# Evictions of the first spans moved from VectorE to ScalarE, small weights converted first, values of two steps issued together

### What is the reference?

```python
xn = _layernorm(x)
a = xn
a = a + global_latent_attn(rmsnorm(a, norm1_w), g_wq, g_kv_down, g_k_up, g_v_up, g_wo)
a = a + local_gqa_attn(rmsnorm(a, norm2_w), l_wq, l_wk, l_wv, l_wo)
h = qat_lora_linear(xn, W_fc, b_fc, A_fc, B_fc)
h = qat_lora_linear(gelu(h), W_proj, b_proj, A_proj, B_proj)
out = x + a * silu(h)
# in the attention, 16 heads of 64, 4 for keys and values:
q, k = qk_norm(rope(q)), qk_norm(rope(k))
probs = softmax(where(mask, q @ k.T / 8, -1e30))
o = (probs @ v) @ wo
```

### What was edited?

ScalarE instead of VectorE takes out of PSUM the pieces of span 0 (queries, keys and values, their turned forms), the queries of span 1 and the turned rows of chunks 4 to 11. ScalarE converts all eight slices of the query weight, VectorE the three small weights, ahead of the rope table; a semaphore of their own lets the first latent matmuls go without the query weight. The sines move behind the first two query pieces. Chunks 2 and 3 of the normalised rows get buffers of their own. In each pair of heads, the values of an even step that isn't the last get the tick of the step after it.

```diff
+IN_PAIR = [_i for _c in range(16) for _p in range(8) for _i in range(STEPS[_c] // 8)]
 for _n, _s in enumerate(STEP):
-    _t = TICK[_n] + LAG[PACE[_s[0]]]
+    _t = TICK[_n if IN_PAIR[_n] % 2 or _s[5] else _n + 1] + LAG[PACE[_s[0]]]
     if _n > 0:
         _t = max(_t, V_TICK[-1] + (HOLD[PACE[_s[0]]] if _s[4] else 0))
     while len(VALUES.get(_t, [])) >= 2:
         _t += 1
...
 W1_TICK = DONE[("xt", 0, 3)] + 1
+for _k in range(11):
+    at("ACT" if _k < 8 else "DVE", W1_TICK, "w1", _k)
 at("DVE", W1_TICK, "table", 0)
-for _k in range(11):
-    at("ACT" if _k < 4 else "DVE", W1_TICK, "w1", _k)
 for _k in range(2):
-    at("ACT", W1_TICK, "sines", _k)
+    at("ACT", DONE[("q", 0, 0, 1)] + 1, "sines", _k)
...
+def by_scalar(pc):
+    kind, u = pc[:2]
+    if kind == "xt":
+        return u == 0 and 4 <= pc[2] < 12
+    return kind in ("lat", "cor") or (kind == "q" and u < 2) or (kind in ("kv", "qt", "kt") and u == 0)
...
 for pc in SLOT:
     _d = DONE[pc]
+    if by_scalar(pc):
+        at("ACT", _d + 1, *pc)
...
     elif pc[0] in ("q", "qt", "kt", "lt", "sc1", "sc2"):
-        at("DVE", _d + 1, *pc)
+        if not by_scalar(pc):
+            at("DVE", _d + 1, *pc)
...
+    xt_more = [take(1024) for _ in range(2)]
...
+    def normed(m):
+        return xt_more[m - 2] if m in (2, 3) else xt[m % 2]
...
-                t.wait_ge(w1_set, 11)
+                t.wait_ge(kvw_set, 3)
...
+                if u == 0:
+                    t.wait_ge(w1_set, 8)
...
+            elif kind in ("q", "kv"):
...
+                s_.wait_ge(fl_ps[b], fcount(pc) + 1)
+                s_.wait_ge(r1_set, m + 1)
+                if kind == "q":
+                    if n >= 2:
+                        s_.wait_ge(nrm_set, n - 1)
+                    s_.activation(qk[n % 2][:, 512 * arg[2]:512 * (arg[2] + 1)], src, AF.Copy,
+                                  scale=rcol).then_inc(fl_ev[b], 1)
+                else:
+                    if arg[1] == 0:
+                        for j in range(2):
+                            s_.wait_ge(xn_st[j], 32)
+                    s_.activation(qk[n % 2][:, 1024:1280], src[:, 0:256], AF.Copy, scale=rcol)
+                    s_.activation(vb[0][:, c], src[:, 256:512].rearrange("p (a x) -> p a x", a=2), AF.Copy,
+                                  scale=rcol).then_inc(fl_ev[b], 1)
+            elif kind == "xt":
...
+                s_.activation(turned_in(pc), psbf[:, c0:c0 + 1024].rearrange("p (k q) -> p k q", k=8),
+                              AF.Copy).then_inc(fl_ev[b], 1)
+            elif kind in ("qt", "kt"):
...
+                    s_.activation(q1f[0][:, :, 128 * t_:128 * (t_ + 1)],
+                                  ps16[:, c0:c0 + 1024].rearrange("p (a q) -> p a q", a=8), AF.Copy).then_inc(fl_ev[b], 1)
...
+                    s_.activation(k1f[0][:, :, 128 * t_:128 * (t_ + 1)],
+                                  ps16[:, c0:c0 + 256].rearrange("p (a q) -> p a q", a=2), AF.Copy).then_inc(fl_ev[b], 1)
...
-                if m >= 2:
+                if m >= 4:
                     v.wait_ge(xn_st[m % 2], 16 * (m // 2))
...
-                v.tensor_scalar(xt[m % 2], chunk(m)[0], st[:, 1:2], st[:, 4:5], ALU.add, ALU.mult).then_inc(xn_set, 1)
+                v.tensor_scalar(normed(m), chunk(m)[0], st[:, 1:2], st[:, 4:5], ALU.add, ALU.mult).then_inc(xn_set, 1)
```

More of the change, by code:

```diff
@@ L329 @@
     at("SP", X_TICK[_u], "x_turn", _u)
+def by_scalar(pc):
[3 more added lines that the diff above has]
+    return kind in ("lat", "cor") or (kind == "q" and u < 2) or (kind in ("kv", "qt", "kt") and u == 0)
 for pc in SLOT:
     _d = DONE[pc]
+    if by_scalar(pc):
+        at("ACT", _d + 1, *pc)
     if pc[0] in ("lat", "cor"):
-        at("ACT", _d + 1, *pc)
+        pass
     elif pc[0] in ("q", "qt", "kt", "lt", "sc1", "sc2"):
-        at("DVE", _d + 1, *pc)
+        if not by_scalar(pc):
+            at("DVE", _d + 1, *pc)
     elif pc[0] in ("xt", "st"):
-        at("DVE", _d + 1, *pc)
+        if not by_scalar(pc):
+            at("DVE", _d + 1, *pc)
         at("SP", _d + 2, "turn_store", *pc)
     elif pc[0] == "kv":
-        at("DVE", _d + 1, *pc)
+        if not by_scalar(pc):
+            at("DVE", _d + 1, *pc)
         at("DVE", _d + 1, "norm_a", *pc[1:])
@@ L448, in build_program @@
     wo = take(8192, dims=(8, 1024))
+    x_off = top[0]
     vb = [take(4096, dims=(16, 2, 128))]
@@ L491, in build_program @@
     st_d, st_k, st_v = take(4096, F32, dims=(8, 256)), take(1024, F32, dims=(2, 256)), take(1024, F32, dims=(2, 256))
+    top[0] = x_off
+    xt_more = [take(1024) for _ in range(2)]
     top[0] = A0
@@ L530, in build_program @@
     dve_seq, act_seq, pool_seq = sem("dve_seq"), sem("act_seq"), sem("pool_seq")
-    w1_in, w1_set, wo1_in, wo2_in = sems("w1_in", 3), sem("w1_set"), sem("wo1_in"), sem("wo2_in")
+    w1_in, w1_set, kvw_set, wo1_in, wo2_in = sems("w1_in", 3), sem("w1_set"), sem("kvw_set"), sem("wo1_in"), sem("wo2_in")
     w2_in, w2_set, w2_st, wq2_in = sem("w2_in"), sem("w2_set"), sem("w2_st"), sem("wq2_in")
@@ L779, in turn_rows @@
                 m = 16 * pc[1] + pc[2]
-                src = xt[m % 2]
+                src = normed(m)
                 t.wait_ge(xn_set, m + 1)
@@ L936, in item @@
                 s_.activation(latf[:, lc, :], bank(fbank(pc)), AF.Copy).then_inc(fl_ev[b], 1)
+            elif kind in ("q", "kv"):
+                n, s, c, m = tile(arg[0], arg[1])
+                pc = (kind,) + arg
+                b = fsem(pc)
+                src = bank(fbank(pc))
+                rcol = r1b[:, m:m + 1]
+                s_.wait_ge(fl_ps[b], fcount(pc) + 1)
[13 more added lines that the diff above has]
+            elif kind == "xt":
+                pc = (kind,) + arg
+                b = fsem(pc)
+                c0 = 1024 * fbank(pc)
+                j = turn_no(pc)
+                s_.wait_ge(fl_ps[b], fcount(pc) + 1)
+                if j >= 6:
+                    s_.wait_ge(tT_st[j % 2], 16 * (j // 2))
+                s_.activation(turned_in(pc), psbf[:, c0:c0 + 1024].rearrange("p (k q) -> p k q", k=8),
+                              AF.Copy).then_inc(fl_ev[b], 1)
+            elif kind in ("qt", "kt"):
+                u, t_ = arg
+                pc = (kind, u, t_)
+                b = fsem(pc)
+                c0 = 1024 * fbank(pc)
+                s_.wait_ge(fl_ps[b], fcount(pc) + 1)
+                if kind == "qt":
+                    s_.activation(q1f[0][:, :, 128 * t_:128 * (t_ + 1)],
+                                  ps16[:, c0:c0 + 1024].rearrange("p (a q) -> p a q", a=8), AF.Copy).then_inc(fl_ev[b], 1)
+                else:
+                    s_.activation(k1f[0][:, :, 128 * t_:128 * (t_ + 1)],
+                                  ps16[:, c0:c0 + 256].rearrange("p (a q) -> p a q", a=2), AF.Copy).then_inc(fl_ev[b], 1)
             elif kind == "norm_r":
@@ L960, in item @@
                     s_.wait_ge(n12_in, 32)
-                    s_.wait_ge(w1_in[0], 16)
+                if k % 4 == 0:
+                    s_.wait_ge(w1_in[k // 4], 16)
                 src6 = st_q[:, k, :].rearrange("p (a b c d e) -> p a b c d e", a=2, b=2, c=4, d=32, e=2)
@@ L1085, in w1 @@
         def w1(k):
[L1086 to L1091, removed]
+            if k == 8:
+                v.wait_ge(n12_in, 32)
                 v.wait_ge(w1_in[2], 48)
@@ L1094, in w1 @@
                     i = v.tensor_scalar(kvd[:, j, :], st_d[:, j, :], n12[:, j:j + 1], None, ALU.mult)
-                i.then_inc(w1_set, 1)
+                i.then_inc(kvw_set, 1)
             elif k == 9:
@@ L1099, in w1 @@
                                       halves(st_k[:, j, :]))
-                i.then_inc(w1_set, 1)
+                i.then_inc(kvw_set, 1)
             else:
-                v.tensor_copy(vup, st_v).then_inc(w1_set, 1)
+                v.tensor_copy(vup, st_v).then_inc(kvw_set, 1)
         def w2(i):
@@ L1163, in item @@
                 rcol = (r1b if a == 0 else r2b)[:, m:m + 1]
+                if kind == "kv" and arg[0] == 1:
+                    v.wait_ge(r1_set, m + 1)
                 if kind == "q":
@@ L1180, in item @@
                 v.wait_ge(fl_ev[fsem(kv)], fcount(kv) + 1)
+                for half in range(2):
+                    q = ("q",) + arg + (half,)
+                    if by_scalar(q):
+                        v.wait_ge(fl_ev[fsem(q)], fcount(q) + 1)
                 squares_free(ss_set, n + 1)
@@ L1463, in item @@
                 q.wait_ge(xn_set, m + 1)
-                q.dma_start(out=xnd[128 * m:128 * (m + 1), :], in_=xt[m % 2]).then_inc(xn_st[m % 2], 16)
+                q.dma_start(out=xnd[128 * m:128 * (m + 1), :], in_=normed(m)).then_inc(xn_st[m % 2], 16)
             elif kind == "turn_store":
@@ L1483, in item @@
                 if u == 1:
-                    q.wait_ge(w1_set, 11)
+                    q.wait_ge(w1_set, 8)
                 if u >= 2:
```

### What does the profiler show before the change?

One profiled execution on the slowest core, in us unless ns is written; L12 is line 12 of the kernel. 1 busy time (PEld: TensorE's weight loads), 2 busy tenths in 40 slices (PEclk: granted clock), 3 DMA queues, 4 the chain that ended last, 5 costly groups with the idle time before them and its releaser, 6 DMA issues.

```text
span 2802.8 us, 44667 instructions; the slowest of 8 cores (2785.3 to 2802.8 us)
## 1 busy us (share of the span) xinstructions
PE 2399.3 (86%) x14618; PEld 1028.0 (37%) x14768; DVE 1214.4 (43%) x1798; ACT 1337.6 (48%) x1883; POOL 623.3 (22%) x1001
## 2 busy tenths in 40 slices
PE   1568888887788888898888988779999999999997
PEld 1223333233232223344443433334444444444443
DVE  6676574666775644356555655310211201102102
ACT  2145677674456667755665555563123132132230
POOL 5021110001111100444665554650000000000000
PEclk9778999999799999888999988879999999999999
DMA  6121233433434441251332322547211211212111
GB/s 187 69 80 63 74 114 107 136 122 116 154 106 133 130 116 35 91 147 69 107 106 81 117 91 76 165 135 254 76 36 56 81 40 61 72 34 75 38 38 53
DMA packets 121135, 268.89 MB, mean 96 GB/s; under 512 B 21504, under 2 KB 26624, under 8 KB 120912
## 3 DMA queue, kind: packets, MB, share of 16 engines
q1 hardware_dynamic: 105472, 214.10, 23.3%
q0 software_dynamic: 14384, 47.72, 5.7%
q10 hardware_dynamic: 1056, 4.19, 0.4%
HBM read 191.52 MB, written 78.64 MB: 96 GB/s over the span
## 4 chain that ended last, share of the span: by engine, by line
PE 66%; DVE 11%; issue 11%; ACT 6%; DMA 4%; POOL 1%; DVEq 1%; SPq 0%; ACTq 0%; POOLq 0%
PE ps L880 16%; PE ps L893 16%; PE ps L836 6%; PE ps L656 6%; PE ps L711 6%; PE ps L819 6%; PE ps L846 5%; ACT arena L913 3%; DMA arena<-W_proj 2%; PE ps L680 1%; DVE arena L1182 1%; ACT arena L923 1%; PE ps L642 1%; DVE arena L1120 1%; PE ps L788 1%
## 5 line engine op out<-in xcount | busy, mean ns | idle before, releaser
L913 ACT ACTIVATE arena<-ps 128x1024 bf16<-128x1024 f32 (+2 forms) x768 | 736.7, 973 | 495.3 <-PE ps L819 492.4
L1364 POOL TENSOR_SCALAR_AFFINE_SELECT arena<-arena 128x256 bf16<-128x256 bf16 x512 | 243.8, 485 | 1188.6 <-ACT arena L913 1187.2
L880 PE MATMUL ps<-arena 128*128 128x512 bf16 x2048 | 443.3, 379 | 1.8 <-DVE arena L1244 1.8
L893 PE MATMUL ps<-arena 128*128 128x512 bf16 x2048 | 443.3, 379 | 0.0
L819 PE MATMUL ps<-arena 64*128 64x512 bf16 (+2 forms) x1984 | 305.6, 342 | 118.7 <-ACT arena L913 109.3
L1338 DVE SCALAR_TENSOR_TENSOR arena<-ps,arena 128x512 f32<-128x512 f32 x64 | 44.3, 692 | 718.6 <-PE ps L893 718.6
L836 PE MATMUL ps<-arena 128*64 128x512 bf16 (+2 forms) x1984 | 320.2, 358 | 22.9 <-DVE arena L1159 16.5
L711 PE MATMUL ps<-arena 128*128 128x512 bf16 x946 | 283.8, 414 | 40.3 <-DVE arena L1224 17.9
L846 PE MATMUL ps<-arena 128*64 128x512 bf16 (+3 forms) x1664 | 306.7, 377 | 0.0
L656 PE MATMUL ps<-arena 128*128 128x512 bf16 x952 | 271.9, 401 | 32.0 <-DVE arena L1244 14.8
L1041 ACT ACTIVATE arena<-ps,arena 128x512 bf16<-128x512 f32 x256 | 175.2, 687 | 250.9 <-PE ps L880 250.8
(11 more groups left out here) (119 smaller groups left out, 2388.5 us busy)
## 6 DMA issues: line engine op xcount, KB each, us to landing
arena<-W_fc SPq DMA_DIRECT2D x64, 512.0 KB, 3.9
arena<-W_proj SPq DMA_DIRECT2D x64, 512.0 KB, 5.0
arena<-x SPq DMA_DIRECT2D x32, 512.0 KB, 4.4
wqT<-arena SPq DMA_DIRECT2D x64, 256.0 KB, 2.2
arena<-x POOLq DMA_DIRECT2D x32, 512.0 KB, 4.5
out<-arena POOLq DMA_DIRECT2D x32, 512.0 KB, 5.3
arena<-xnT SPq DMA_DIRECT2D x15, 1024.0 KB, 5.6
xnd<-arena SPq DMA_DIRECT2D x32, 256.0 KB, 2.0
```

Source lines behind the costliest of these rows:

```text
L880: i = t.matmul(bank(fk % 4), wfcT[:, fk, k, :], fx[sp % 2][:, :, k, :], start=(k == 0), stop=(k == 7))
L893: i = t.matmul(bank(4 + n % 4), h2[:, fk, 128 * tci:128 * (tci + 1)], wpjT[:, 4 * half:4 * half + 4, fk // 8, fk % 8, :], start=(fk == 0), ...
L913: s_.activation(ptb[n % N_PT][:, :, q0:q1], ps[:, 1024 * j:1024 * (j + 1)].rearrange("p (h q) -> p h q", h=2)[:, :, q0:q1], AF.Exp, scale= ...
L1364: i = p.affine_select(out=ap, in_=ap, pattern=[[0, 2], [1, 128]], compare_op=ALU.is_ge, fill=0.0, base=0, channel_multiplier=-1)
```

### How long did it take before?

| what | us or share |
|---|---|
| time, median of three (lowest, highest) | 3043.67 (2807.1, 3077.52) |
| profiled execution: its time, its span | 2804.35, 2802.8 |
| spans of the eight cores | 2785.3 to 2802.8 |
| PE busy | 2399.3 (86%) |
| ACT busy | 1337.6 (48%) |
| DVE busy | 1214.4 (43%) |
| POOL busy | 623.3 (22%) |
| chain that ended last: PE, DVE, issue, ACT, DMA | 66%, 11%, 11%, 6%, 4% |
| PE busy in 0 to 60, 60 to 120, 120 to 180 us | 8.06, 30.54, 41.99 |
| DVE busy in the same | 40.42, 49.51, 39.86 |
| ACT busy in the same | 17.97, 6.99, 26.64 |

### What was expected?

It took the start to be bound by store waits, norm weights and VectorE's row-tile period, the long remainder by TensorE. 16 + 11 + 5 + 8 = 40 us off 2807.1 gave 2767 us, range 2735 to 2795.

### Faster or slower?

About level: a run takes 0.29% less time than it did.

The changed kernel takes 0.9971 of the time of before, 95% interval 0.9961 to 0.9981. Beside a before of some 2802 us that is 8 us less (5 to 11).

A forecast was written before the change was run, and what follows sets the result against it.

The forecast's parts named there:

- First latent at 32, first query at 42: At the start: latent matmuls near 32 us in place of 56.64, first query near 42 in place of 61.6.
- 16 us gained at the first rope: At the first rope: sines wait for the table, made near 47 us, behind query evictions; 16 us gained, not 20.
- 11 us gained over three row tiles: Span 0's row tiles: VectorE sets a 13.74 us period; about 4 us of evictions out of each of three gives 11.
- 5 us in the stage after it: Stage after the row tiles, with the next span's query evictions moved too: perhaps 5 us gained.
- 8 us for the grouped values: Long spans: about 96 steps move, saving score-value changes of about 0.10 us; about 8 us after ScalarE's exponents bind.
- The rival named in the prediction: ScalarE's order holds evictions behind weights and sines; uncovered exponents cost 96 times 0.3 us; ends near 2810 us.
- the long remainder: The rest of the kernel after the gains: TensorE's, said to keep the shift.

The follow-up runs named there:

- the start alone: The changed kernel with the old tick for the values, so only the start differs from the kernel before; ratio 0.9952 (0.9934 to 0.9969), 13 us faster.

### Why was the prediction wrong?

The forecast was 2767 us, 40 us under the 2807.1 us of before that it started from. Measured were 8 us.

The main cause of the measured outcome: the start's new order (small weights ahead of the rope table, two buffers more) brought the first latent matmul 20.8 us forward, and only 9.7 us of that was left at the first scores (medians of the eight cores). 17.5 us were left at the first query, for ScalarE converted all eight weight pieces by itself in 13.44 us, and 8.0 at the first tile norm, for the eviction ahead of it stood behind the sines in ScalarE's list. With order and buffers alone, all the newly moved evictions left on VectorE, the first scores were already 10.1 us earlier and the kernel took 0.9969 of the time (3 to 14 us less), which covers the whole measured gain. On top of that the moved evictions added nothing at the first scores (9.0 us earlier with them, 10.1 without): they lost 5 us at the first tile norm and took 3 us out of the three distances behind it. Whether they are worth a few us in time the intervals don't settle. The grouped values brought nothing, or a small loss. That, with the evictions on ScalarE, its list kept much of the lead from arriving is shown by the kernel in which only two places of that list were changed: its first scores came 18.3 us earlier than before, against 9.0 for the same start with the old list. Of the 9 us between these two at most some 4 can be the clock's, an estimate: the halved level was granted for 31 us of the time before the first scores, and for 40 with the old list. The times don't show the gain: 0.9948 of before, next to 0.9952.

**First latent at 32, first query at 42, in place of 56.6 and 61.6.** The mechanism held: the wait for the stores is gone, and eight weight pieces took ScalarE 13.44 us, as counted. Two terms were mis-sized. The norm weights were taken to land at 28.2, the issue of the first of their two loads plus the median of both; the engines wait for the second, which landed at 32.75 (29.84 in the old trace). And the small weights took VectorE 4.6 us, not 3. So the latents came at 37.8 and the queries at 46.6, about 5 us late. The weights converted here use the first of the two loads alone, which landed at 28.1; waiting for that one only wasn't tried.

**16 us gained at the first rope.** This step failed. The tile norm ahead of it started 6.1 us earlier (66.82 against 72.91 on the slowest cores; 8.0 in the medians). About 5 of the 10 us that were missing had come down from the norm weights; the other 5 are ScalarE's list. The prediction saw that the sines sit behind the query evictions, and priced them as waiting for the table. It did not see what sits behind the sines: the eviction of the first keys and values, next in the list. The two table loads and six sines ran from 53.74 to 59.56, the eviction ended at 60.4, and VectorE had idled 7.68 us for it. With that eviction ahead of the sines the wait was 1.88 us and the norm started at 60.87. The table loads took 1.28 us each here, so the two are 2.6 of the 5.8 us. The Trainium skill, "ScalarE: Activation LUTs", section "What ACT_TABLE_LOAD costs", gives about 1283 ns for the load, which the trace shows too, and about 1380 ns more for a drain at each switch, which it doesn't: the first sine started 0.02 us after its table was loaded.

**11 us gained over three row tiles, because VectorE's work set their 13.7 us.** This step failed too, and it is the price of ScalarE's order, taken as 1 us, that failed. That VectorE's work set the old distance was read rightly: it was busy for 13.05 of the 13.74 us. But from the first to the fourth tile norm the time went from 39.98 us (72.91 to 112.89) to 38.93 (66.82 to 105.75), one us, while VectorE's busy time in it fell by 9.7. With the work gone another loop set the distance: the turned queries' eviction waits in ScalarE's list for the rsqrt of a row norm, that one for VectorE's sums, TensorE's next queries for the eviction, the next keys and values for the queries, and VectorE's next squares for their eviction. Eight query matmuls in that loop also ran at the halved clock (3.56 us, against 1.89 at the full one), and a load of x ended 2.41 us of waiting in the first distance, so not all of the loop's length is the list's. The evictions moved alone, on the old start, shortened the three distances by 3.1 us (medians) and brought the first scores 1.8 us earlier. With the eviction ahead of the two rsqrts the last two distances were 10.0 and 8.5 us, and VectorE was again busy for 9.5 and 7.0 of them. That is about the 9.7 us (13.7 less 4) that the prediction had in mind.

**5 us in the stage after it.** About 2 came: the lead grew from 9.7 us at the first scores to 11.6 at the end of span 0. The start without the grouped values gained 2.9 there, the evictions alone 1.6, and order and buffers without them lost 0.2.

**8 us for the grouped values.** The count was right (95 of 768 steps move, by the schedule), and so was the suspicion that little would come. The gain is excluded: alone, the grouping measured 2.5 us slower (1 faster to 6 slower), so a loss isn't shown either. It saves changes between scores and values at some 0.10 us each (an estimate from the starts of rows), and leaves more scores with no values in front of them while ScalarE works. One such wait is 0.52 us, and in the medians of the cores TensorE's waits for exponents rose from 83 to 93 and from 100.6 to 106.6 us between 200 and 1890 us. The rival named in the prediction priced this at 0.3 us for each of 96 steps, 29 us in all, which was far too much. By the schedule 95 more score steps do have no values in their tick (400 against 305), but most of them don't wait. In its other half, evictions held behind the sines, that rival had the mechanism that did eat most of the start's gain.

**Clock.** The late changes of the lead go with TensorE's granted clock and not with the grouped values. The halved level was granted for 332 us of the execution before and 358 after, means of the cores. Between the ends of spans 3 and 7 the changed kernel's lead shrank from 10.3 to 4.5 us; the start alone, with 338 us at that level, lost only 0.7 between the first scores and the end of span 7. The forecast held that the long remainder keeps the shift. From the first scores to the feed-forward network the changed kernel lost 4.6 us (means) and had 19.9 us more at the halved level, which at 0.29 us each would be 5.8, an estimate from all cores of the eight profiles. Whether the change brought on the extra time at the halved level, or this one execution, the slowest of the seven compared, happened to have it, isn't settled.

The chances were the soundest part of the forecast: 0.69 for a time within 2%, where it stayed. The start is a small part of the whole, so even the full 20.8 us would have been under 1%.

### What carries over to other kernels?

An eviction moved to an idle engine gains only if its place in that engine's list is ready when its data is: before moving it, write down the item just ahead of it there and what that item waits for. An engine that is busy nearly throughout a period does set it, but work taken off it shortens the period only down to the next loop; follow that loop (who frees the bank, who frees the buffer) through all engines and time it before the whole saving is counted. Where a wait is for several loads, take the landing of the last and not the median. A gain at the first mark of a stage, here 20.8 us, is to be followed to the mark where the bound engine takes over, before it is put into the sum. And compare medians of all cores, with their time at the halved clock: two slowest cores, or two executions, can differ by more than the gain.

### What did the runs show of the hardware?

- The norm weights, 4 KB each, landed a median of 25.3 us after issue before and 27.0 after, while the 2 MB pieces of the query weight, issued 4 to 5 us later, took 19.5 and 20.6 us. In both traces these small loads went to the same queue behind four loads of x. What held them wasn't tried.
- Taking a turned tile of 128x1024 two-byte elements out of PSUM took VectorE 0.68 us and ScalarE 1.00 to 1.03 us; 128x512 in f32 took VectorE 0.75 and ScalarE 0.69. So the same move between these engines is a loss for one kind of piece and a small gain for the other.
- The halved clock of TensorE was granted for 33 us before the first scores in the kernel before, 38 to 40 in the kernels with a shorter start, 31 in the one with ScalarE's list changed and 25 with the evictions moved alone (means of the cores). Eight query matmuls took 3.56 us at that level and 1.89 at the full one (from 84.10 and from 74.43 us after).
- Over the attention, a us more at the halved clock went with 0.29 us more of time (64 cores in eight profiles; 0.27 within the profiles of one kernel).
